# An attention block and an eight-expert layer: paced weight loads, fewer warm-up products, and channel key products in two pairs

**Profile.** One profiled execution on the slowest core, in us unless ns is written; L12 is line 12 of the kernel. 1 busy time (PEld: TensorE's weight loads), 2 busy tenths in 40 slices (PEclk: granted clock), 3 DMA queues, 4 the chain that ended last, 5 costly groups with the idle time before them and its releaser, 6 DMA issues.

```text
span 81.1 us, 1336 instructions; the slowest of 8 cores (80.2 to 81.1 us)
## 1 busy us (share of the span) xinstructions
PE 76.8 (95%) x482; PEld 62.6 (77%) x482; DVE 59.4 (73%) x162; ACT 44.2 (55%) x73; POOL 6.2 (8%) x25
## 2 busy tenths in 40 slices
PE   2999999989999999999999999999999999999980
PEld 1334688544998976879989988998998868999970
DVE  3079788996999929999999999683199938250840
ACT  4235894999975987990079109607923986000000
POOL 6230050000000700000000001400000000000000
PEclk9999999999999999999999999999999999999999
DMA  0999999999300000000000000000000000000022
GB/s 9 252 188 284 323 292 342 327 271 356 131 0 0 0 0 0 0 0 0 8 4 0 0 0 0 0 0 0 8 0 0 0 0 0 0 0 8 0 65 69
DMA packets 3623, 5.96 MB, mean 73 GB/s; under 512 B 536, under 2 KB 1184, under 8 KB 3616
## 3 DMA queue, kind: packets, MB, share of 16 engines
q1 hardware_dynamic: 3472, 5.84, 24.2%
q10 hardware_dynamic: 144, 0.03, 0.2%
HBM read 5.60 MB, written 0.26 MB: 72 GB/s over the span
## 4 chain that ended last, share of the span: by engine, by line
PE 91%; ACT 3%; issue 1%; DVE 1%
PE ps_y L228 33%; PE ps_h L234 8%; PE ps_h L199 8%; PE ps_h L201 7%; PE ps_h L200 7%; PE ps_a L352 4%; PE ps_a L228 2%; PE ps_a L205 2%; PE ps_a L199 1%; PE ps_a L310 1%; PE ps_h L257 1%; PE ps_a L201 1%; PE ps_a L200 1%; PE ps_a L319 1%; PE ps_a L333 1%
## 5 line engine op out<-in xcount | busy, mean ns | idle before, releaser
L387 ACT ACTIVATE g<-ps_h,small_sb 128x512 f32<-128x512 f32 x32 | 21.1, 689 | 14.6 <-PE ps_h L201 14.3
L228 PEld LDWEIGHTS ps_y<-w_sb,g 128*128 128x128 f32 x240 | 27.8, 192 | 1.0 <-issue 0.5
L228 PE MATMUL ps_y<-w_sb,g 128*128 128x128 f32 x240 | 28.2, 275 | 0.0
L199 PE MATMUL ps_h<-x_hi,w_hi 128*128 128x512 f32 x29 | 12.4, 428 | 0.3 <-ACT g L387 0.3
L201 PE MATMUL ps_h<-x_hi,w_lo 128*128 128x512 f32 x29 | 11.5, 396 | 0.0
L200 PE MATMUL ps_h<-x_lo,w_hi 128*128 128x512 f32 x29 | 11.4, 394 | 0.0
L234 PE MATMUL ps_h<-warm 128*128 128x512 bf16 x19 | 7.4, 565 | 1.5 <-DVE warm L514 1.5
L511 DVE SCALAR_TENSOR_TENSOR acc<-ps_y,w_tok,acc 128x128 f32<-128x128 f32 x24 | 6.7, 342 | 2.6 <-PE ps_y L228 2.6
L488 DVE TENSOR_TENSOR w_lo<-w_sb,w_hi 128x512 fp32r<-128x512 f32 x7 | 4.8, 684 | 5.1 <-ACT w_hi L377 5.1
L199 PEld LDWEIGHTS ps_h<-x_hi,w_hi 128*128 128x128 f32 x29 | 5.5, 189 | 2.2 <-ACT g L387 1.2
L234 PEld LDWEIGHTS ps_h<-warm 128*128 128x128 bf16 x19 | 2.5, 136 | 5.4 <-issue 3.9
(11 more groups left out here) (174 smaller groups left out, 108.6 us busy)
## 6 DMA issues: line engine op xcount, KB each, us to landing
w_sb<-w SPq DMA_DIRECT2D x16, 256.0 KB, 7.6
mats_sb<-mats SPq DMA_DIRECT2D x1, 640.0 KB, 9.0
x_tok<-x_own SPq DMA_DIRECT2D x1, 256.0 KB, 3.3
xp_tok<-x_pre SPq DMA_DIRECT2D x1, 256.0 KB, 5.3
out<-out_sb SPq DMA_DIRECT2D x4, 64.0 KB, 1.6
kvr_sb<-kvr SPq DMA_DIRECT2D x1, 192.0 KB, 6.0
small_sb<-small ACTq DMA_DIRECT2D x1, 26.5 KB, 3.5
b_sb<-b SPq DMA_DIRECT2D x1, 4.0 KB
```

Source lines behind the costliest of these rows:

```text
L199: mm(dst, w_h, a_h, start=True, stop=False)
L228: last = mm(dst, g[:, e % G_BUFS, m, n * P:(n + 1) * P], w_sb[:, e, 1, m * P:(m + 1) * P], start=(m == 0), stop=(m == HC - 1))
L387: A_(g[:, e % G_BUFS, m, :], H[i % 3][:], ACT.Gelu, bias=vec(B1 + i)).then_inc(gelu_done, 1)
```

**Starting point.**

| what | value |
|---|---|
| timed, two executions | 83.03 and 93.72 us, median 88.38 us |
| the profiled execution | 82.88 us |
| its span, slowest core (core 4) | 81.1 us; the cores' spans go from 80.2 to 81.1 us |
| TensorE products, busy | 76.8 us (95% of the span) |
| VectorE / ScalarE / GpSimd busy | 73% / 55% / 8% |
| chain that ended last | TensorE 91%, ScalarE 3%, VectorE 1% |
| DMA | 5.96 MB, of which 16 weight loads of 256 KB |

**Reference program.**

```python
xn = _layernorm(x)                       # x: (4, 1024, 128)
x = x + attn(xn) + moe(xn)

# attn: RWKV time mix (keys, values, a scan over time), then a channel mix
xk = h * f_tmk + hx * (1.0 - f_tmk)
xr = h * f_tmr + hx * (1.0 - f_tmr)
kk = square(relu(xk @ f_kw.T))           # 512 hidden channels
x = x + sigmoid(xr @ f_rw.T) * (kk @ f_vw.T)

# moe: 8 experts, softmax router, best two of them, all computed densely
for e in range(8):
    hid = gelu(xn @ W1[e].T + b1[e])     # 128 -> 512
    out = out + (hid @ W2[e].T + b2[e]) * w_e
```

**Change tried.** SyncE waits ahead of the loads of experts 3 to 7 until the first up block of the expert three before is done (the matrices of the attention part follow expert 4's loads). The warm-up products ahead of the transposes go from 17 to 11. The four channel key blocks no longer stand together ahead of expert 6's down products: two come ahead of them, two between the second and the third token tile.

```diff
             for e in range(3, EXP):
+
+                sp.wait_ge(up_done, HC * (e - 3) + 1)
                 sp.dma_start(w_sb[:, e, 0, :], w12[e, 0]).then_inc(w1_in[e], 16)
                 sp.dma_start(w_sb[:, e, 1, :], w12[e, 1]).then_inc(w2_in[e], 16)
...
-            def down(e):
+            def down(e, tiles=range(NT)):
...
-                for n in range(NT):
+                for n in tiles:
...
             pe.wait_ge(warm_ready, 1)
-            keep_busy(9)
+            keep_busy(8)
             pe.wait_ge(const_ready, 8)
             pe.wait_ge(x_own_in, 16)
-            keep_busy(5)
+            keep_busy(1)
             pe.wait_ge(own_stats, 1)
-            keep_busy(2)
+            keep_busy(1)
             pe.wait_ge(rstd_own, 1)
             keep_busy(1)
...
                 if e == 5:
                     turn_h2()
-                if e == 6:
+                if e != 6:
+                    down(e)
+                else:
                     gate_in()
-                    channel_in(range(HC))
-                down(e)
-                if e == 6:
+                    channel_in((0, 1))
+                    down(e, (0, 1))
+                    channel_in((2, 3))
+                    down(e, (2, 3))
                     channel_out()
```

**Estimate beforehand.** The prediction took TensorE's order of work to set the end, the chain that ended last being 91% TensorE. It summed 0.5 + 0.27 = 0.8 us, from 83.0 to 82.2 us, with a range of 81.4 to 83.3 us.

**Effect.** Run time went down by 0.59%.

| what | before | after |
|---|---|---|
| median of all timed executions | 82.92 us (27) | 82.56 us (28) |
| ratio of the executions compared | | 0.9941, 95% interval 0.9923 to 0.9959 |
| profiled execution, spans of the cores | 80.2 to 81.1 us | 79.8 to 81.4 us |

The ratio is taken without executions in which one die ran visibly longer than the other, while the medians hold them all and differ by 0.36 us. By the ratio the change gains 0.49 us of 82.92 us (0.0059 × 82.92).

A forecast was written before the change was run, and what follows sets the result against it.

The forecast's parts named there:

- The warm-up products: At the slowest core's start: 11 instead of 17 free TensorE about 1 us earlier, of which about 0.5 us comes through.
- the wait taken out between the channel key blocks: At the end: half of expert 6's down products fill the third block's wait for ScalarE, saving 0.27 us on every core.
- no new wait: At the end: the last block's squares come ready just ahead of the channel output products, so none was expected.
- The paced loads: Loads of later experts' weights: they act where nothing waits, all being in by about 22 us; put at 0.
- The way to the other side: Start of expert 0: paused warm-up delays TensorE's faster level; nine slow products add 1.8 us, less 0.8 us saved: 84.0 us.

**Why the prediction held in its time, and which term was mis-sized.**

The forecast was 82.2 us from 83.0 us, the sum of 0.5 us at the start, 0.27 us at the end and nothing for the loads. Measured were 0.49 us, a ratio of 0.9941 (0.9923 to 0.9959): the right direction, with one term more than twice too large. That the time lies inside the range of 81.4 to 83.3 us says little, as the unchanged 82.9 us lies in it too; what tells is each term against its own run.

**The main cause of the measured gain** is the wait taken out between the channel key blocks. With only the blocks put in two pairs the kernel took 82.64 us against 82.94 us, ratio 0.9966 (0.9948 to 0.9983), which is 0.28 us of the 0.49 us. Forecast were 0.27 us, read from one product that took 0.50 us where its neighbour took 0.23 us. It is on every core: from the gate products (`gate_in`) to the last output operation all 24 cores of the three traced kernels with the blocks in two pairs took 14.57 to 14.58 us, and all 24 of the three others 14.84 to 14.87 us. So all of it arrived, and no new wait came in its place, as forecast.

**The paced loads** were put at 0, because all loads had landed by 22 us and the weights held back are used later. That held: alone they gave a ratio of 0.9996 (0.9978 to 1.0014). TensorE never waited for one of these loads, and the stretch between the attention keys and the gate products was 46.33 us before and 46.35 us with the loads paced.

**The warm-up products** were put at 0.5 us and gave 0.22 us alone, ratio 0.9974 (0.9950 to 0.9998). This is the step that failed, in its size. The 0.5 us came from the slowest core of one execution, core 4, where the 17 warm-up products held the transposes back by 1 us and VectorE's own work would still hide half of that. The mechanism held: on the cores at the full clock the warm-up has left the chain and VectorE's splitting of the weights is the limit. What failed was to carry the slowest core of one execution over to the kernel. The time is that of the slowest of eight cores, and once core 4 is relieved, the next core sets it. The traces give a measure: where VectorE was the limit, the attention keys (the first products with `kvr_sb`) started 12.86 us after VectorE first read the input (16.72 - 3.86 us on core 1 before, 16.84 - 3.98 us on core 0 after; 12.85 to 12.87 us on all eight cores with the shorter warm-up and the channel blocks in pairs but the loads unpaced). Warm-up or clock add to that. With this floor, worked out and not run, three profiled executions with 17 products give:

| execution with 17 products | slowest core: keys start | latest first reading + 12.86 | gain left |
|---|---|---|---|
| the kernel before | 17.58 us | 4.27 + 12.86 = 17.13 us | 0.45 us |
| only the channel blocks in pairs | 17.39 us | 4.40 + 12.86 = 17.26 us | 0.13 us |
| only the loads paced | 17.38 us | 4.33 + 12.86 = 17.19 us | 0.19 us |

The prediction was read from the first row, which is the largest. The mean of the three is 0.26 us, near the 0.22 us measured; three executions are few, so this supports the account and does not prove it. Where the chain has no warm-up in it, the landing of the input on the latest of eight cores sets the start, and no part of the change touches that.

**The way to the other side** was named as a later rise of TensorE's clock after a warm-up with pauses, at 1.8 us for nine slow products. It came true on single cores, in two forms and at a lower price. With 11 warm-up products alone, a core whose input took 4.31 us paused 0.72 and 0.43 us in the warm-up. It had reached the higher level, and lost it after the pauses: its granted clock fell to 0.50 and was 0.57 in the mean of 8 to 12 us. Its products of 512 columns came 0.43 us apart, 0.23 us later on, and its span was 82.3 us against 80.0 to 80.3 us on the other cores. The late input alone accounts for 1.21 us of the difference in start to the next latest core (5.07 against 3.86 us), the clock for 0.70 us (13.56 us from the first reading to the attention keys instead of 12.86 us). In the profiled execution of the whole change, cores 6 and 7, whose inputs were the latest there, had their products 0.43 us apart until after 10 us, so the clock rose late on them; they took 13.22 and 13.41 us, which puts the clock at 0.36 and 0.55 us. A pause alone did not do it: core 0 of that execution paused 0.43 us and took 12.86 us.

With 17 warm-up products the products at the start ran without a pause, and a core whose clock rose late lost about as much (13.47 us on core 4). What the shorter warm-up adds is a loss on the cores whose input is late already. **With it came a set of longer executions.** Four of 12 with the shorter warm-up alone were between 83.33 and 84.16 us, 8 of 28 with the whole change between 83.25 and 83.81 us; with the channel blocks alone none was above 82.81 us, and with the paced loads alone none above 83.11 us. The traced core whose clock fell has a mean granted clock of 0.979 over its span. The slowest core shows the same 0.979 in 3 of those 4 and in 7 of those 8 (the eighth is the profiled one just described), and in one of 83.24 us with warm-up and channel blocks changed together. No core shows it in any of the 59 executions with 17 products that were measured beside these runs. The medians of all executions, 82.92 and 82.56 us, differ by 0.36 us. The means differ by less: 82.71 us for all 28 after, against 82.91 us for the 25 of 27 before that stayed below 84 us. With the shorter warm-up alone the mean of all 12 is 82.99 us, against 82.90 us for the kernel before in 33 of 35 executions (without two above 93 us): as far as 12 executions show, the longer ones took back the whole gain at the start.

The Trainium skill, "TensorE: Matmul & The Clock Gate", section "What's actually happening", says that TensorE's clock gate knows a half and a full rate only. The spacings agree: 0.43 and 0.23 us for products of 512 columns, and a mean such as 0.57 is then a stretch that holds both.

What stays open: why the input lands late on some cores. It took 2.65 to 4.31 us over all traces here, with landings above 4 us from issue in the profiled executions of the changed kernel and of the shorter warm-up alone only, both of them longer executions. The products issued before 4.4 us are the same in all kernels, which speaks against the warm-up as a cause, but no run tested it. Nor did a run take out the pauses and keep the 11 products, so that the pauses make the clock fall is argued from one traced core. How much of the 0.22 us at the start the late clock takes in the executions that the ratio holds was not separated either.

**What to carry to other kernels.**

TensorE set the end here, and a short wait in its order that every core had, the one for a bank between two blocks, was worth its full length; work that is ready can be put into such a wait. A gain at the start is worth only as much as the slowest core keeps of it: take the distance from each core's input to its first real work, in several executions, before you size it from one core. Fewer products ahead of the input leave pauses exactly on the core whose input is late, and there the clock was seen to come late or to fall back as well; so look at the spread of the executions, not only at the ratio.

**What the hardware showed beyond that.**

TensorE's faster level came at very different times on the eight cores of one launch, though all started their warm-up at 1.46 us without a pause: before the change core 3 started its transposes at 6.67 us and core 4 at 8.07 us, each behind the same 17 products. The granted clock recorded for core 4 was 1.00 in that stretch, while its products came 0.43 us apart, and so it was for core 6 after the change until about 10.7 us. Where a core had reached the higher level and lost it, the record did show it (0.57 in the mean of 8 to 12 us with the shorter warm-up alone). The spacing of equal products is the surer sign.

Spreading the loads from 22 us to some 45 us left the stretch from the attention keys to the gate products as it was (46.33 us on core 4 before, 46.35 us with the loads paced alone), with TensorE busy for 40.00 of the 40 us from 24 to 64 us in both. So loads running beside the products did not slow them measurably here.
